# Half of a softmax's normalisation on ScalarE instead of VectorE, in the first cross attention of a perceiver

**Profiler page.** The page is one execution under the profiler, slowest core; times in us unless marked ns, Lnnn a source line. Parts: engine busy times, 40 slices in busy tenths (PEclk is TensorE's granted clock), DMA queues, the critical chain, the costliest instruction groups (busy, mean ns, idle before and its releaser), DMA issues. The chain is left out here.

```text
span 1921.4 us, 36896 instructions
## 1 busy us (share of the span) xinstructions
PE 1726.2 (90%) x12461; PEld 1493.1 (78%) x12462; DVE 1265.2 (66%) x3223; ACT 844.2 (44%) x1945; POOL 554.8 (29%) x622
## 2 busy tenths in 40 slices
PE   4999999999999999996899678899797899858997
PEld 3999999998999899994677568889553456557997
DVE  7888888887888788885466456446444488852332
ACT  3666665655566566662443134444232233312232
POOL 4111111111111111113233374465211455412332
PEclk8999999999999999997899869999899799958999
DMA  4121212211122112212000010000651400081110
GB/s 127 45 62 61 61 59 61 56 56 49 56 59 61 40 60 61 62 59 80 1 0 0 0 45 5 18 23 0 195 173 37 168 1 0 0 285 40 54 50 26
DMA packets 84561, 110.45 MB, mean 57 GB/s; under 512 B 10188, under 2 KB 62455, under 8 KB 84281
## 3 DMA queue, kind: packets, MB, share of 16 engines
q1 hardware_dynamic: 80746, 99.58, 16.6%
q0 software_dynamic: 2944, 8.13, 1.4%
q10 hardware_dynamic: 720, 0.79, 0.1%
HBM read 97.46 MB, written 7.21 MB: 54 GB/s over the span
## 5 line engine op out<-in xcount | busy, mean ns | idle before, releaser
L108 POOL TENSOR_SCALAR x_rstd<-x_mv 128x1 f32<-128x1 f32 (+1 forms) x71 | 19.4, 274 | 668.7 <-DVE x_mv L84 668.5
L477 ACT CAST x_e_T_hi<-x_e_T_ps 128x384 fp32r<-128x384 f32 x256 | 110.5, 483 | 230.5 <-PE x_e_T_ps L324 230.4
L124 DVE TENSOR_TENSOR x_e_T_lo<-x_e_T_ps,x_e_T_hi 128x384 fp32r<-128x384 f32 x256 | 130.8, 552 | 75.4 <-ACT x_e_T_hi L477 74.3
L485 ACT ACTIVATE x_e<-x_s_ps,x_neg_max 128x320 f32<-128x320 f32 x258 | 136.2, 528 | 92.3 <-DVE x_neg_max L586 88.2
L336 PE MATMUL x_s_ps<-x_xn_T_hi,x_qk_hi 128*128 128x320 f32 x516 | 172.6, 334 | 4.1 <-DVE x_qk_lo L124 4.1
L336 PE MATMUL x_s_ps<-x_xn_T_hi,x_qk_lo 128*128 128x320 f32 x516 | 161.4, 313 | 0.0
L336 PE MATMUL x_s_ps<-x_xn_T_lo,x_qk_hi 128*128 128x320 f32 x516 | 161.2, 312 | 0.0
L411 PE MATMUL x_u_ps<-x_e_T_hi,x_xn_hi 128*128 128x256 f32 x512 | 151.0, 317 | 0.0
L586 DVE TENSOR_REDUCE x_neg_max<-x_s_ps 128x1 f32<-128x320 f32 x258 | 125.4, 486 | 23.1 <-PE x_s_ps L336 21.8
L411 PE MATMUL x_u_ps<-x_e_T_hi,x_xn_lo 128*128 128x256 f32 x512 | 132.4, 281 | 0.0
L2650 ACT ACTIVATE m_xT<-m_bank,m_b 128x128 f32 x184 | 50.1, 384 | 148.1 <-PE m_bank L2598 148.1
(11 more groups left out here) (446 smaller groups left out, 4948.0 us busy)
## 6 DMA issues: line engine op xcount, KB each, us to landing
m_w<-L_ffn_W SPq DMA_DIRECT2D x16, 1024.0 KB, 15.5
x_wq_raw<-w SPq DMA_DIRECT2D x34, 256.0 KB, 3.4
x_raw<-ctx SPq DMA_DIRECT2D x66, 128.0 KB, 2.1
x_wv<-w SPq DMA_DIRECT2D x32, 256.0 KB, 3.0
x_wo<-w SPq DMA_DIRECT2D x32, 256.0 KB, 2.6
x_wk<-w SPq DMA_DIRECT2D x32, 256.0 KB, 2.8
x_keys_T<-ctx_T SPq DMA_DIRECT2D x4, 2048.0 KB, 10.0
x_rows<-ctx SPq DMA_DIRECT2D x4, 2048.0 KB, 15.8
```

The costliest lines, as they stand in the source:

```text
L108: step.wait(nc.gpsimd.tensor_scalar(rstd[:, 0:n], mv[:, 0:n, 1], EPS, 1.0, ALU.add, ALU.mult))
L124: return eng.tensor_tensor(lo, x, hi.bitcast(F32), ALU.subtract)
L477: nc.scalar.copy(e_T[0][:, :, h, :], e_T_ps[:, h, 0:3 * P].rearrange("p (c n) -> p c n", c=3)).then_inc(e_T_hi, 1)
L485: nc.scalar.activation(e[:, h, :], s_ps[:, h, 0:ALLK], ACT.Exp, bias=neg_max[:, h:h + 1], accum_out=total[:, h:h + 1]).then_inc(exp_ready, 1)
```

**Timings so far.**

| what | value |
|---|---|
| time, median of 3 runs | 1917.83 us (1914.47 to 1919.18) |
| profiled execution, its time and its span | 1923.1 us, 1921.4 us |
| TensorE matmuls busy | 1726.2 us, 90% |
| VectorE busy | 1265.2 us, 66% |
| ScalarE busy | 844.2 us, 44% |
| GpSimd busy | 554.8 us, 29% |
| mean granted TensorE clock, as a share of full speed | 0.935 |
| the first 855 us: matmuls, VectorE, ScalarE busy | 819, 697, 502 us |

**Reference program.**

```python
lat = layer_norm(latents, ln_l_g, ln_l_b)
x = layer_norm(x, ln_m_g, ln_m_b)
q = lat @ Wq
k, v = split(concatenate([x, lat], axis=1) @ Wkv)
dots = einsum('bhid,bhjd->bhij', q, k) * dim_head ** -0.5
attn = softmax(dots, axis=-1)
out = einsum('bhij,bhjd->bhid', attn, v)
return out @ Wout
```

**Patch.** ScalarE gets a `normalise`, called after the two exponentials of each step: it waits for both reciprocals and multiplies half 1 of `e` into `p`. VectorE computes both reciprocals and multiplies half 0 alone. One semaphore for `p` becomes two, one for each half.

```diff
                 def turn_e(n):
                     for h in range(2):
-                        pe.wait_ge(p_ready, 2 * n + h + 1)
+                        pe.wait_ge((p_0_ready, p_1_ready)[h], n + 1)
...
+                def normalise(n):
+                    act.wait_ge(share_ready, 2 * n + 2)
+                    nc.scalar.mul(p[:, 1, 0:ALLK], e[:, 1, :], share[:, 1:2])
+                    nc.scalar.mul(p[:, 1, ALLK:LK], e[:, 1, KEYS:ALLK], share[:, 1:2]).then_inc(p_1_ready, 1)
...
                     exponent(n + 1, 1)
                     if m % 2 == 0:
                         U = BODY * LOOP // 2 * gg + m // 2
+                        normalise(n + 1)
                         store_qk(U + 1)
...
                     else:
                         i, at = 4 * j + FIRST + t // 2, 4 * jj + FIRST + t // 2
+                        normalise(n + 1)
                         if m % 4 == 1:
                             store_q(2 * j + t // 4 + 1)
...
-                def normalise(n, h):
-                    dve.wait_ge(exp_ready, 2 * n + h + 1)
-                    nc.vector.reciprocal(share[:, h:h + 1], total[:, h:h + 1]).then_inc(share_ready, 1)
-                    dve.wait_ge(share_ready, 2 * n + h + 1)
-                    nc.vector.tensor_scalar(p[:, h, 0:ALLK], e[:, h, :], share[:, h:h + 1], None, ALU.mult)
-                    nc.vector.tensor_scalar(p[:, h, ALLK:LK], e[:, h, KEYS:ALLK], share[:, h:h + 1], None, ALU.mult).then_inc(p_ready, 1)
+                def normalise(n):
+                    for h in range(2):
+                        dve.wait_ge(exp_ready, 2 * n + h + 1)
+                        nc.vector.reciprocal(share[:, h:h + 1], total[:, h:h + 1]).then_inc(share_ready, 1)
+                        if h == 0:
+                            dve.wait_ge(share_ready, 2 * n + 1)
+                            nc.vector.tensor_scalar(p[:, 0, 0:ALLK], e[:, 0, :], share[:, 0:1], None, ALU.mult)
+                            nc.vector.tensor_scalar(p[:, 0, ALLK:LK], e[:, 0, KEYS:ALLK], share[:, 0:1], None, ALU.mult).then_inc(p_0_ready, 1)
```

More of the change, by code:

```diff
@@ L219, in cross_attention_0 @@
         hat_ready, hat_mm, hat_hi, hat_lo, rows_hi, rows_lo = (sem(n) for n in ("hat_ready", "hat_mm", "hat_hi", "hat_lo", "rows_hi", "rows_lo"))
-        qk_mm, qk_hi, qk_lo, s_mm, max_ready, exp_ready, share_ready, p_ready = (sem(n) for n in ("qk_mm", "qk_hi_sb", "qk_lo_sb", "s_mm", "max_ready", "exp_ready", "share_ready", "p_ready"))
+        qk_mm, qk_hi, qk_lo, s_mm, max_ready, exp_ready, share_ready, p_0_ready, p_1_ready = (
+            sem(n) for n in ("qk_mm", "qk_hi_sb", "qk_lo_sb", "s_mm", "max_ready", "exp_ready", "share_ready", "p_0_ready", "p_1_ready"))
         e_T_mm, e_T_hi, e_T_lo, u_mm, u_sb, o_mm, o_sb, y_mm, y_added = (sem(n) for n in ("e_T_mm", "e_T_hi_sb", "e_T_lo_sb", "u_mm", "u_sb", "o_mm", "o_sb", "y_mm", "y_added"))
@@ L563, in _ @@
                 exponent(0, 1)
+                normalise(0)
                 first_turned(2)
@@ L620, in slot @@
                     maximum(n + 1, 1)
-                    normalise(n + 1, 0)
-                    normalise(n + 1, 1)
+                    normalise(n + 1)
                     if m % 2 == 0:
@@ L705, in _ @@
                 first_pair_stats(3)
-                normalise(0, 0)
-                normalise(0, 1)
+                normalise(0)
                 first_pair_norm(3)
```

**Forecast.** The prediction took TensorE's back-to-back matmuls to bound the stage: VectorE's saving counted 0 and ScalarE's delays were absorbed, so the sum on the path was 0. It forecast 1918 us, 8 times in 10 between 1912 and 1930.

**After the run.** Slower: a run takes 1.5% more time than it did.

The kernel takes 1946.04 us after the change (median of 4 runs, 1941.98 to 1946.85) and 1916.8 us before it in the same comparison: ratio 1.0147, 95% interval 1.0129 to 1.0166. It is slower by 1.5%, beyond the top of the range.

The account below looks back on a forecast made before the run.

Parts of the forecast that it names:

- VectorE's relief: In each step of the changed stage VectorE gives up 0.39 us and a shorter multiply; claimed saving on the path 0.
- the price of the multiplies: ScalarE's multiplies ahead of the even step's qk copy: estimated 0.47 us for 320 elements, 0.27 us for 64.
- In the other steps ScalarE is late by about 0.7 us too, with over 2 us of matmuls in hand.: Odd steps: ScalarE about 0.7 us late, covered by over 2 us of TensorE matmuls, so no cost on the path.
- the margin of 0.2 us: Even step, between VectorE's qk remainder and TensorE's scores: claimed to shrink from 0.47 to about 0.2 us and still hold.
- The way to the slower side: VectorE's queue hands odd steps' lateness to 64 even steps; TensorE waits 0.2 to 0.3 us each, 13 to 19 us; slower: 0.23.

**Why the prediction was wrong.**

**The main cause.** ScalarE's two multiplies were put ahead of two copies for which VectorE waits: that of the turned context tile in odd steps, and that of the qk product in even ones. VectorE makes the remainder of qk from the second, and TensorE's scores need that remainder. It now comes late: from 330 us on, in one step of eight TensorE starts its scores 1.18 us later, in another 0.44 us. Over the stage that is 25.6 us between the two profiled executions, of the 26.4 us by which the stage ends later. With the same multiplies behind those copies the kernel took 1918.29 us against 1915.87 us before; with them in place it took 1946.04 us against 1916.8 us. The medians differ by 29 us (25 to 32 us by the interval), so some 3 us were not located.

**Right: TensorE bounds the stage, and VectorE's relief is worth nothing.** VectorE's busy time fell by 68.5 us over the execution. With the multiplies on ScalarE but behind the two copies, so with the relief and hardly any new delay, the kernel was no faster (ratio 1.0013, interval 0.9999 to 1.0027).

**Right: the price of the multiplies, taken by itself in an even step.** It was put at 0.47 us for 320 elements and 0.27 us for 64, and the shift of the qk copy at 0.99 us. The trace shows 0.47 us from the start of the long multiply to that of the short one, 0.24 us from there to the copy, and 0.38 us of waiting ahead of them, for VectorE first finishes half 0 and then takes the reciprocal of half 1: 1.09 us. The Trainium skill, page "ScalarE: Activation LUTs", section "What ACT_TABLE_LOAD costs", gives 186 ns, 0.833 ns for each element and 93 ns for a per-partition operand; as an estimate from that page, 546 and 332 ns. The trace shows 563 and 333 ns.

**The step that failed: "In the other steps ScalarE is late by about 0.7 us too, with over 2 us of matmuls in hand."** The forecast asked whether TensorE would need what the odd step delays, and left out VectorE, which waits for the copy of the turned tile in the middle of its own list. The delay was also larger than 0.7 us: in the traced odd step the copy of the tile was 1.44 us late. With the even steps' multiplies moved back it was 1.04 us late in the step that answers to it; that much the odd step's own multiplies cost, and the rest came from the even step ahead. VectorE waited up to 1.6 us there, 92.9 us over the stage against 13.6 us before, and every operation behind it was late: in the traced pair of steps the first exponential of the even step started 1.30 us late. The Trainium skill says in "Perfetto Trace Analysis", section "Tensor Engine Instruction (MATMUL, LD_WEIGHTS)", that ScalarE's and VectorE's queues are strictly first in, first out; the trace agrees, for the five operations behind the tile's remainder all slid along, and the one behind them was 1.31 us late.

**So the margin of 0.2 us did not hold.** It was what would be left between the end of the remainder of qk and the scores in an even step whose exponentials start on time. Of the four kinds of even step one kept it (0.2 us at 454 us of the trace); the kind from which it was read lost 0.08 us, the others 0.44 and 1.18 us. In the step that lost most, the qk copy was 2.34 us late: 1.22 us was handed on by the second exponential and 1.12 us was its own. Of that, 0.82 us was slack between the copy and VectorE, and 0.35 us TensorE's margin; the rest stopped TensorE. That both parts are needed is shown: with the multiplies moved back in odd steps alone the kernel took 1919.72 us, in even steps alone 1919.04 us, and either way the remainder was ready in time in that step (by 0.23 and 0.12 us).

**The way to the slower side was the right mechanism, wrongly sized.** The prediction had named it beside its forecast: lateness of the odd steps handed on by VectorE, at 0.2 to 0.3 us in each of 64 even steps, 13 to 19 us. It is two large stalls in eight steps (about 18 and 5 us over the stage, and 1 us in a third), not one small stall in each of four even steps. The worst step follows the odd one in which VectorE also prepares two more tiles (the latents' remainder and Wq's); that the length of its list decides how large the stall is was not tested. A chance of 0.23 for the slower side rested on one kind of even step of four, the only one followed with numbers.

**Another cause falls: that TensorE gets the half of `p` that ScalarE now makes too late.** With ScalarE's multiplies added into a tile that nothing reads, and VectorE doing all of the real work, the kernel took 1942.84 us.

**What to carry to other kernels.**

- Work that moves to a less busy engine is placed in that engine's order, and the place decides: put it behind whatever another engine stands waiting for, if its own reader still gets it in time. The same multiplies cost 29 us ahead of two awaited copies and about 2 us, within the noise, behind them.
- Check the slack at every waiter, not only at the bottleneck engine: a middle engine with an ordered list turns a late input for one item into lateness of all behind it. Two delays that are each absorbed can cost many times as much together (here 29 us against 3 or 4 us each), so follow the longest repeated pattern (here eight steps), in its fullest step.
- A time margin of a few tenths of a microsecond, read in one step, holds for that step alone.

**What the runs showed of the hardware that was not expected.**

A TensorE that is kept waiting may show less idle time than it loses: where the scores start 1.18 us later, the matmul's record shows 0.94 us of waiting (the weight load's 1.17 us), and where they start 0.44 us later, the matmul's shows 0.19 us (the weight load's 0.43 us). Of the 25.6 us lost, the matmul records show 16.2 us (20.3 us of waits for the remainder, less the 4.1 us of before), the weight loads' 23.1 us. The distance between the starts of two fixed operations of a step gives nearly the whole.
